# Quantised rows stored as rows and loaded by the DMA transpose; first token's columns formed in the attention

**Trace summary.** The page is one execution under the profiler, slowest core; times in us unless marked ns, Lnnn a source line. Parts: engine busy times, 40 slices in busy tenths (PEclk is TensorE's granted clock), DMA queues, the critical chain, the costliest instruction groups (busy, mean ns, idle before and its releaser), DMA issues.

```text
span 1556.9 us, 30383 instructions; the slowest of 8 cores (1541.6 to 1556.9 us)
## 1 busy us (share of the span) xinstructions
PE 1442.9 (93%) x7386; PEld 662.1 (43%) x7386; DVE 1212.0 (78%) x2381; ACT 997.5 (64%) x1588; POOL 635.1 (41%) x1030
## 2 busy tenths in 40 slices
PE   4989899989999988877999999999999999999996
PEld 1434444444444433333444444444444444444442
DVE  0147777656887776889989899899899899898853
ACT  0234655425766655777777778778778778777642
POOL 5001111111111113666556657566566566545311
PEclk9999999999999999999999999999999999999998
DMA  9936777754666675110021130120121021010111
GB/s 170 191 89 180 245 238 243 257 190 149 225 228 242 232 244 143 69 35 1 1 67 50 42 75 28 55 63 34 49 62 55 29 62 55 28 51 32 53 70 41
DMA packets 82591, 170.35 MB, mean 109 GB/s; under 512 B 39120, under 2 KB 39408, under 8 KB 82416
## 3 DMA queue, kind: packets, MB, share of 16 engines
q1 hardware_dynamic: 67120, 128.54, 25.4%
q0 software_dynamic: 15296, 39.87, 10.5%
HBM read 141.11 MB, written 41.96 MB: 118 GB/s over the span
## 4 chain that ended last, share of the span: by engine, by line
PE 65%; DVE 12%; issue 9%; DMA 6%; ACT 4%; POOL 2%; DVEq 1%; SPq 1%; ACTq 0%; POOLq 0%
PE bank L667 27%; PE bank L630 23%; PE bank L446 4%; PE bank L458 4%; PE bank L482 2%; DMA STA<-w1t 2%; DMA WqB<-wq 2%; PE bank L504 2%; DVE misc L832 2%; DVE F_y L947 1%; ACT F_g L1219 1%; PE bank L526 1%; DVE bst L819 1%; ACT A_P L1113 1%; DVE XS L813 1%
## 5 line engine op out<-in xcount | busy, mean ns | idle before, releaser
L630 PE MATMUL bank<-F_xq,W1q 128*128 128x512 bf16 (+1 forms) x2048 | 489.4, 383 | 3.3 <-DVE F_hs L938 3.3
L667 PE MATMUL bank<-W2q,F_g 128*128 128x512 fp8e4 x2048 | 477.6, 379 | 5.1 <-ACT F_g L1228 5.1
L1371 POOL TENSOR_TENSOR F_y<-F_y,F_z 128x512 f32<-128x512 f32 (+1 forms) x256 | 346.8, 1355 | 259.4 <-ACT F_z L1207 258.7
L667 PEld LDWEIGHTS bank<-W2q,F_g 128*128 128x128 bf16 x2048 | 199.9, 98 | 248.2 <-issue 8.7
L630 PEld LDWEIGHTS bank<-F_xq,W1q 128*128 128x128 fp8e4 x2048 | 198.5, 98 | 244.0 <-issue 17.4
L1199 ACT ACTIVATE F_y<-F_hs,cols 128x512 f32<-128x512 f32 x256 | 184.4, 720 | 153.9 <-DVE F_hs L938 138.2
L938 DVE TENSOR_TENSOR F_hs<-bank,F_m 128x512 f32<-128x512 f32 (+1 forms) x256 | 174.6, 682 | 56.2 <-PE bank L630 46.3
L1219 ACT ACTIVATE F_g<-F_y,cols 128x512 bf16<-128x512 f32 x256 | 184.0, 719 | 33.5 <-DVE F_y L947 32.4
L947 DVE SCALAR_TENSOR_TENSOR F_y<-F_hs,cols,F_y 128x512 f32<-128x512 f32 (+1 forms) x256 | 192.8, 753 | 2.1 <-POOL F_y L1371 2.1
L1022 DVE TENSOR_TENSOR F_u<-F_g,F_sbc 128x512 int8<-128x512 bf16 x256 | 192.2, 755 | 2.1 <-ACT F_sbc L1235 2.1
L1228 ACT CAST F_g<-F_u 128x512 bf16<-128x512 int8 x256 | 154.7, 605 | 48.4 <-DVE F_u L1022 47.9
(11 more groups left out here) (126 smaller groups left out, 1531.6 us busy)
## 6 DMA issues: line engine op xcount, KB each, us to landing
STA<-w1t SPq DMA_DIRECT2D x64, 512.0 KB, 6.7
STA<-w2t SPq DMA_DIRECT2D x48, 512.0 KB, 7.1
XS<-x SPq DMA_DIRECT2D x32, 512.0 KB, 4.9
s_xln<-XS POOLq DMA_DIRECT2D x32, 512.0 KB, 4.2
F_xt<-s_xln SPq DMA_DIRECT2D x32, 512.0 KB, 3.2
out<-F_xt SPq DMA_DIRECT2D x32, 512.0 KB, 2.6
XT<-xt POOLq DMA_DIRECT2D x32, 256.0 KB, 17.6
s_xqT<-XQG POOLq DMA_DIRECT2D x32, 256.0 KB, 3.1
```

Of the source, the lines that this page charges most:

```text
L630: mm = pe.matmul(out=B[4 + (n + 2) % 3][:, 0:w], lhsT=W1q[:, e8, s * 128:(s + 1) * 128], rhs=F_xq[c % 2][:, e8, 0:w], start=(e8 == 0), sto ...
L667: mm = pe.matmul(out=B[2 * (j % 2) + h][:], lhsT=F_g[:, grow(c, cs), t * 128:(t + 1) * 128], rhs=W2q[:, cs, h * 512:(h + 1) * 512], start= ...
L1371: pool.tensor_tensor(out=y, in0=y, in1=F_z[n % 2][:, a:512], op=ALU.add).then_inc(tap0_done, 1)
```

**Timings so far.**

- median of three runs: 1559.13 us (1558.17 to 1580.51)
- the profiled execution, its span: 1556.9 us
- spans of the eight cores in it: 1541.6 to 1556.9 us
- TensorE busy: 1442.9 us (93%)
- VectorE busy: 1212.0 us (78%)
- ScalarE busy: 997.5 us (64%)
- GpSimd busy: 635.1 us (41%)
- attention: 0 to about 598 us

**Computes.**

```python
# attention; the softmax is over the queries i of a key j
scores = einsum('bie,bje->bij', q, k) / sqrt(E);  scores[j > i] = -inf
x = layernorm(X + einsum('bij,bje->bie', softmax(scores, axis=-2), v))

# feed-forward, E = 1024, hidden 4096
def bit_linear(x, w):
    return einsum('bsd,hd->bsh', act_quant(x), weight_quant(w))
# act_quant: round(127 x / max|row|) in -128..127, scaled back; weight_quant: -1, 0, 1 times mean|w|
h = bit_linear(x, w1)
h = silu(depthwise_conv1d(h, conv_w, conv_b))   # 3 taps along the tokens, zero padding
out = layernorm(x + bit_linear(h, w2))
```

**Modification.** The bf16 rows of a tile go to HBM as rows, from two buffers, and `load_tokens` reads 512 rows with one transposing DMA. TensorE's transposes, ScalarE's copies out of PSUM and their waits are gone. The columns of token 0 are formed in iteration 30 of the attention, in one bank, scaled by one VectorE instruction and kept in `carries`, so that chunk 0 takes its edge from there on GpSimd as the later chunks do.

```diff
-    s_xqT = dscr("s_xqT", [NR, 128, E], BF16)
+    s_xq = dscr("s_xq", [NB * T, E], BF16)
...
+            if I == NT:
+                sp.wait_ge(xq_stored[0], 16)
+                sp.dma_start_transpose(out=xq0[:], in_=s_xq[0:16, :]
+                                       ).then_inc(xq0_in, 16)
+            if I == NT + 11:
+                sp.wait_ge(m1_stored, 16)
+                sp.dma_start(out=m10[:], in_=s_m1[0:1].partition_broadcast(128)
+                             ).then_inc(m10_in, 16)
...
+            r0 = t0 + w - 512
...
             for p in range(2):
-                sp.wait_ge(xqT_stored[p], 16 * (2 * c + 2))
+                sp.wait_ge(xq_stored[p], 16 * min(2 * c + 3 - p, NT))
             sp.wait_ge(m1_stored, 16 if c < 3 else 32)
-            for k in range(4):
-                z = min(128, w - 128 * k)
-                sp.dma_start(out=F_xq[par][:, :, 128 * k:128 * k + z],
-                             in_=s_xqT[4 * c + k].rearrange("p (e t) -> p e t",
-                                                            e=ECH)[:, :, 0:z]
-                             ).then_inc(xq_in[par], 16)
+            sp.dma_start_transpose(out=F_xq[par][:], in_=s_xq[r0:r0 + 512, :]
+                                   ).then_inc(xq_in[par], 16)
...
         load_tokens(0)
-        sp.wait_ge(s_mm, 2 * NSC)
-        sp.dma_start(out=F_m10[:], in_=s_m1[0:1].partition_broadcast(128)
-                     ).then_inc(xq0_in, 16)
         load_tokens(1)
...
-        def xq_transposes(g, xb):
-            pe.wait_ge(xqbf_done, g + 1)
-            for e8 in range(ECH):
-                mm = pe.transpose(out=xb[:, e8 * 128:(e8 + 1) * 128],
-                                  in_=XQ[:, e8 * 128:(e8 + 1) * 128],
-                                  identity=iden_bf[:])
-            mm.then_inc(xq_tr, 1)
+        def first_token():
+            pe.wait_ge(wtern_done, 32)
+            pe.wait_ge(xq0_in, 16)
+            for s in range(HCH):
+                for e8 in range(ECH):
+                    mm = pe.matmul(out=B[3][:, s:s + 1],
+                                   lhsT=W1q[:, e8, s * 128:(s + 1) * 128],
+                                   rhs=xq0[:, e8, 0:1],
+                                   start=(e8 == 0), stop=(e8 == ECH - 1))
+            mm.then_inc(h0_mm, 1)
...
-            if I >= 3:
-                pe.wait_ge(v_done, min(2 * I + 1, 2 * NR))
-                if I == NR:
-                    pe.wait_ge(xqstg_done, NR - 3)
-                xq_transposes(I - 3, X6)
+            if I == NR - 2:
+                first_token()
...
-            if c == 0:
-                if s >= 3:
-                    pe.wait_ge(h0e_done, s - 2)
-                for e8 in range(ECH):
-                    mm = pe.matmul(out=B[(7, 2, 3)[s % 3]][:, s:s + 1],
-                                   lhsT=W1q[:, e8, s * 128:(s + 1) * 128],
-                                   rhs=xq0[:, e8, 0:1],
-                                   start=(e8 == 0), stop=(e8 == ECH - 1))
-                mm.then_inc(h0_mm, 1)
...
+        def first_column():
+            dve.wait_ge(h0_mm, 1)
+            dve.wait_ge(m10_in, 16)
+            dve.wait_ge(carry_zero, 1)
+            dve.tensor_scalar(out=carries[:, :, 1], in0=B[3][:, 0:HCH],
+                              scalar1=m10[:, 0:1], scalar2=None, op0=ALU.mult
+                              ).then_inc(h0_done, 1)
...
+            if I == NR - 1:
+                first_column()
...
-            if c == 0:
-                s = n
-                dve.wait_ge(h0_mm, n + 1)
-                dve.wait_ge(xq0_in, 16)
-                dve.tensor_scalar(out=F_hs[n % 3][:, 1:2], in0=B[(7, 2, 3)[s % 3]][:, s:s + 1],
-                                  scalar1=F_m10[:, 0:1], scalar2=None,
-                                  op0=ALU.mult).then_inc(h0e_done, 1)
...
         def xq_to_bf16(g):
             act.wait_ge(xqm_done, g + 1)
-            if g:
-                act.wait_ge(xq_tr, g)
-            act.copy(out=XQ[:], in_=XQ8[:]).then_inc(xqbf_done, 1)
-
-        def xq_stage(g, xb):
-            act.wait_ge(xq_tr, g + 1)
-            xv = xb[:, 0:1024].rearrange("p (e t) -> p e t", e=ECH)
-            edge = XQG[(g - 1) % 2][:, :, 127:128] if g else xq0[:]
-            act.copy(out=edge, in_=xv[:, :, 0:1]).then_inc(xqedge_done, 1)
             if g >= 2:
-                act.wait_ge(xqT_stored[g % 2], 16 * (g // 2))
-            act.copy(out=XQG[g % 2][:, :, 0:127], in_=xv[:, :, 1:128]
-                     ).then_inc(xqstg_done, 1)
+                act.wait_ge(xq_stored[g % 2], 16 * (g // 2))
+            act.copy(out=XQ[g % 2][:], in_=XQ8[:]).then_inc(xqbf_done, 1)
...
+        def store_xq(g):
+            pool.wait_ge(xqbf_done, g + 1)
+            pool.dma_start(out=s_xq[g * 128:(g + 1) * 128, :], in_=XQ[g % 2][:]
+                           ).then_inc(xq_stored[g % 2], 16)
...
         for n in range(NSLOT):
-            if HCH <= n < NS:
+            if n < NS:
                 edge(n)
```

More of the change, by code:

```diff
@@ L102, in build_program @@
     cvec = P_("cvec", [128, ECH], F32)
-    xq0 = P_("xq0", [128, ECH, 1], BF16)
+    xq0 = P_("xq0", [128, ECH, 16], BF16)
+    carries = P_("carries", [128, HCH, 2], F32)
+    m10 = P_("m10", [128, 1], F32)
     wvec = P_("wvec", [128, ECH], F32)
@@ L136, in build_program @@
     RQ = RS + 8192
-    RF = RQ + 7168
+    RF = RQ + 5120
     V0 = mem.at(R0, "V0", [128, NT, E], BF16)
@@ L149, in build_program @@
     XS = [mem.at(RS + 4096 * i, f"XS{i}", [128, E], F32) for i in range(2)]
[L150 to L153, removed]
+    XQ = [mem.at(RQ + 2048 * i, f"XQ{i}", [128, E], BF16) for i in range(2)]
+    XQ8 = mem.at(RQ + 4096, "XQ8", [128, E], I8)
     NWS = 128
@@ L174, in build_program @@
     F_z0 = F_("F_z0", [128, 512], F32)
-    F_carry = F_("F_carry", [128, HCH, 2], F32)
     F_Mx = F_("F_Mx", [128, 512], BF16)
@@ L203, in build_program @@
     F_m1 = [F_(f"F_m1_{i}", [128, 512], F32) for i in range(2)]
-    F_m10 = F_("F_m10", [128, 1], F32)
     stack = contextlib.ExitStack()
@@ L208, in build_program @@
          for i in range(8)]
-    X0 = B[0][:].bitcast(BF16)
-    X1 = B[1][:].bitcast(BF16)
-    X6 = B[6][:].bitcast(BF16)
     X7 = B[7][:].bitcast(BF16)
@@ L248, in build_program @@
     s1v_done = signal("s1v_done"); xqm_done = signal("xqm_done")
-    xqbf_done = signal("xqbf_done"); xq_tr = signal("xq_tr")
-    xqstg_done = signal("xqstg_done"); xqedge_done = signal("xqedge_done")
-    xqT_stored = signals("xqT_stored", 2)
+    xqbf_done = signal("xqbf_done"); xq_stored = signals("xq_stored", 2)
     m1t_mm = signal("m1t_mm"); m1t_done = signal("m1t_done")
@@ L260, in build_program @@
     wtern_done = signal("wtern_done"); taps_done = signal("taps_done")
-    xq0_in = signal("xq0_in"); h0_mm = signal("h0_mm")
-    hs_zero = signal("hs_zero"); h0e_done = signal("h0e_done")
+    xq0_in = signal("xq0_in"); m10_in = signal("m10_in"); h0_mm = signal("h0_mm")
+    carry_zero = signal("carry_zero"); h0_done = signal("h0_done")
     xq_in = signals("xq_in", 2); m1_in = signals("m1_in", 2)
@@ L420, in sync_program @@
         for p in range(2):
-            sp.wait_ge(xqT_stored[p], 16 * NR // 2)
+            sp.wait_ge(xq_stored[p], 16 * NR // 2)
             sp.wait_ge(xln_stored[p], 16 * NR // 2)
@@ L565, in tensor_program @@
             if I < NR - 4:
-                if I >= 4:
-                    pe.wait_ge(xqstg_done, I - 3)
                 if I >= 2:
@@ L613, in w1_group @@
             if s == 0:
-                pe.wait_ge(xq_in[c % 2], 64 * (c // 2 + 1))
+                pe.wait_ge(xq_in[c % 2], 16 * (c // 2 + 1))
             if n >= 3:
@@ L617, in w1_group @@
             else:
-                pe.wait_ge(xqstg_done, NR - 2)
                 pe.wait_ge(xres_done, (0, 2 * NR - 1, 2 * NR)[n])
-            if c == 0:
-                if s >= 3:
-                    pe.wait_ge(h0e_done, s - 2)
-                for e8 in range(ECH):
-                    mm = pe.matmul(out=B[(7, 2, 3)[s % 3]][:, s:s + 1],
-                                   lhsT=W1q[:, e8, s * 128:(s + 1) * 128],
-                                   rhs=xq0[:, e8, 0:1],
-                                   start=(e8 == 0), stop=(e8 == ECH - 1))
-                mm.then_inc(h0_mm, 1)
             for e8 in range(ECH):
@@ L631, in w1_group @@
                                lhsT=W1q[:, e8, s * 128:(s + 1) * 128],
-                               rhs=F_xq[c % 2][:, e8, 0:w],
+                               rhs=F_xq[c % 2][:, e8, 512 - w:512],
                                start=(e8 == 0), stop=(e8 == ECH - 1))
@@ L639, in max_transposes @@
                 pe.wait_ge(sbc_done, c)
-            else:
-                pe.wait_ge(h0e_done, HCH)
             for j in range(4):
@@ L662, in w2_step @@
                 else:
-                    pe.wait_ge(xqstg_done, NR)
                     pe.wait_ge(m1t_done, 2)
@@ L678, in tensor_program @@
                 w1_group(n)
-            if n == 1:
```

(35 more changed lines are left out.)

**Forecast.** The prediction took TensorE to set the pace in the attention, where the change acts first. Its terms summed as 1559 - 22 + 9 - 2 - 4 = 1540, plus 3 us for a later load: 1543 us, 1527 to 1568 in 8 cases of 10.

**After the run.** About level: a run takes 0.43% more time than it did.

The changed kernel takes 1565.89 us (median of 16 runs, 1559.08 us for the kernel before, also 16): ratio 1.0043, 95% interval 1.0029 to 1.0057. It is slower by about 7 us, where 16 us less were forecast.

A forecast was written before the change was run, and what follows sets the result against it.

The forecast's parts named there:

- a gain of 22 us in the attention: Attention: transposes' 18.2 us of TensorE time and 13.4 us of waits, 31.6 us in all, go; 22 us counted as gained.
- a loss of 9 for the first token: Ahead of tile 29's values: 32 groups of eight narrow matmuls, 11 to 13 us in one piece, partly hidden; 9 us lost.
- 2 won at the seam: Seam: the first dequantisation's 2.9 us wait for token 0's scale shrinks, as that scale comes early; 2 us gained.
- 4 in chunk 0: Chunk 0: VectorE loses a 0.22 us instruction in 32 slices, 7 us; 4 counted, since GpSimd gets 32 edge copies.
- 3 added for a slow load: Allowance of 3 us on the 1540 us sum, for a transposing load that lands later.
- TensorE sets the pace: Attention: TensorE, busy 188 of 200 us in the middle stretch, sets the pace.
- to come back at other products: Attention: some of TensorE's removed waits return at other products, as VectorE is busy 140 of 200 us with long chains.
- VectorE catches up meanwhile: First token in attention: its matmuls hide only in TensorE's idle time, about 2 us an iteration, while VectorE catches up.
- The way in which the kernel was to end slower: Chunk 0: 1 MB transposing DMA several times slower, start 50 us late, about 1590 us or more; over 2% slower 0.11.

**Why the prediction was wrong.**

The prediction was 1543 us, with 1527 to 1568 as its range, made up of a gain of 22 us in the attention, a loss of 9 for the first token, 2 won at the seam, 4 in chunk 0, and 3 added for a slow load. The time, 1565.89 us, lies inside the range near its upper end, but the forecast gain is a loss of 0.43% (0.29 to 0.57).

**The main cause, outright.** The change took 30 us of TensorE's time out of a place where it was slack, and put 8 us in one piece into a place where TensorE is waited for. Shown by two runs: with the transposes put back alone the changed kernel takes 1564.6 us instead of 1565.9, so they cost nothing; with the first token's 256 one-column matmuls spread over seven iterations of the attention instead of standing in one piece it takes 1556.6 us, level with the kernel before (ratio 0.9997, 0.9980 to 1.0014), so the piece is the loss. (The first token is the feed-forward's column of token 0.)

**Transposes and their waits gone, 22 us gained: this step failed.** It read "TensorE is busy 188 of 200 us" as "TensorE sets the pace". The pace is set by a ring of waits: row bias on VectorE, two products on TensorE, the add of the value bias, and then 8.3 us of VectorE's list, 14.8 us a turn, in which, on most tiles, the transposes do not lie. (The row bias is one small instruction of VectorE a tile, which TensorE's next products wait for.) A wait of TensorE was counted as lost time, although the next wait for the row bias would have taken up whatever it gave back. Measured, averaged over the cores: 1.8 us gained by the time that the weighted values of tile 27 of the 32 are added, nearly all of it on tiles 12 to 15, where the values, which the transposes stood ahead of, end after VectorE's list; while TensorE's waits for the row bias grew from 18.7 to 40.7 us. The prediction expected some waits "to come back at other products"; nearly all did. That the ring is there was shown from the other side as well: one VectorE operation in it made 1.0 us shorter made five turns 0.94 us shorter each. And the gain did not last: with the transposes put back the values of tile 31 are added at the same time as without them (601.3 and 601.4 us). Without them TensorE waits longer and was granted less clock at the end of the attention, 0.85 against 0.92 from 540 to 600 us, which the prediction put at nothing. That this took back the 1.7 us was not tried by itself.

The Trainium skill, Perfetto Trace Analysis, section Identifying the Most-Contended Engine, says that the busy share of matmuls is a poor measure of how near TensorE is to its limit, because pipelined matmuls look smaller in the trace, and takes the share of weight loads in its place. This case's runs agree that the busy share misleads: with matmuls busy for 188 of 200 us the weight loads took 89 of 200, and 30 us more or less of TensorE's work moved the kernel by under 2 us. That the overlap of matmuls is the reason, no run here shows.

**First token, 9 us lost: right in kind, short in size.** The prediction had 11 to 13 us of matmuls, of which some would hide. The add of the values of tile 31, the last, ends 10.7 us late after a lead of 1.8 at tile 27, so the loss was 12.5. The matmuls themselves take 7.9 us, less than predicted: 0.25 us a group of eight back to back, where the single groups it was read from took 0.34 to 0.40. The rest comes from what follows them. "VectorE catches up meanwhile" was wrong: it had nothing left to do and stood idle for 6.8 and 2.3 us before the two halves of the next add of values. And the clock, which the prediction put at nothing, was at its lower level: on the slowest core granted 0.50 from 570 us, while the narrow matmuls ran, to 576.5. The values behind them took 8.3 us on the average core instead of 6.21, and the value projection after that 5.2 instead of 3.6. By these two groups 3.7 of the 12.5 us are the clock's, which is an estimate. The spread version gives back 10.0 of the 12.5 us.

The Trainium skill, TensorE: Matmul & The Clock Gate, section What's actually happening, says that the array's clock is halved or released by how busy the array has lately been. The traces agree in so far as the level fell during waits of TensorE; that it fell as well while 256 matmuls of one column were being issued is not seen from TensorE's busy share, which was 6.80 of the 6.80 us before.

**Seam, 2 us won less 3 for a slow load: 3.3 us won, and for another reason.** The seam is the passage from the last add of the attention to the feed-forward. The prediction had its first product start when the last values are added, and won 2 us because the scale of token 0 comes early. From the first product to the first dequantisation nothing was won: 4.3 us before, 4.6 in the changed kernel, as the row of scales is now queued behind the transposing load. What moved is the first product itself, from 0.9 us after the last add to 2.7 us before it. In the kernel before it started within half a microsecond of the landing of the tokens on every core, so it waited for that load. The transposing load is faster, 8.1 us from start to landing against 10.0 for the four plain pieces, and starts 1.7 us earlier against the last add. So that the gain has the forecast sign is luck. The Trainium skill, Advanced Engine Details and Errata, section X-Bar Transpose (TRN2), says that transposing DMAs are as fast as plain ones; these numbers agree. The way in which the kernel was to end slower, a transposing load several times slower, did not happen. It ended slower another way.

**Chunk 0, 4 us won: 2.4.** In the first chunk of the feed-forward VectorE has 32 small instructions less, for which 4 us were counted. From the first dequantisation to the first product with W2 it takes 116.6 us, before 119.0; with the first token's matmuls spread, 116.6 as well. TensorE's 32 groups of narrow matmuls left this chunk too, so which of the two won it stays open. Later chunks stayed as forecast.

The sum as measured, in means over the cores: -1.8 + 12.5 - 3.3 - 2.4 = +5.0 us, and the end is 5.1 us later. The median of the timed runs, which go by the slowest core, is 6.8 us later.

**What to carry to other kernels.**

Before counting what an operation costs, follow one turn of the loop from a wait back to itself and see whether the operation lies on it; on a busy engine outside that ring, removing 30 us of work and waits gave 1.7. The same slack takes added work nearly for nothing if it comes in pieces smaller than the wait of each turn (pieces of up to 1.15 us, with 1.9 us of wait still left behind one: 2.5 us lost in all), and 8 us of work cost 12.5 where they stood in one piece ahead of what the ring's other engine needed next.

**What the runs showed of the hardware that was not expected.**

- A transposing DMA of 512 rows by 1024 bf16 took 7.4 us from issue to landing (median of 8) and kept the issuing queue for 5.3 us (3.8 to 10.0), so a small load queued behind it starts that much later. At the end of the attention the same 1 MB took 8.1 us, and 10.0 us in four plain pieces (means over the cores).
- The granted clock fell to 0.50 while 256 matmuls of one column with 128x128 weights were being issued, 7.9 us in all with one pause of 1.1 us, and full-width matmuls behind them came every 0.43 us. In the changed kernel TensorE had waited 3.7 us shortly before. But with the transposes put back five of the eight cores show no low clock from 530 us until the narrow matmuls run, and it fell while they did. Spread in pieces of 32 or 40 between wide products the narrow matmuls took 0.95 to 1.15 us a piece.
